# Larger first transfers on one queue, earlier statistics of x, and another order of the first scores

**Profile.** The page is one execution under the profiler, slowest core; times in us unless marked ns, Lnnn a source line. Parts: engine busy times, 40 slices in busy tenths (PEclk is TensorE's granted clock), DMA queues, the critical chain, the costliest instruction groups (busy, mean ns, idle before and its releaser), DMA issues.

```text
span 49.7 us, 979 instructions; the slowest of 8 cores (48.7 to 49.8 us)
## 1 busy us (share of the span) xinstructions
PE 44.6 (90%) x335; PEld 35.4 (71%) x335; DVE 31.3 (63%) x96; ACT 28.1 (56%) x52; POOL 35.7 (72%) x45
## 2 busy tenths in 40 slices
PE   0999999999999999999998989999999999999600
PEld 0999997888777555554623756688998999998200
DVE  2408842995999969991341685389989994730300
ACT  0654630796967887697584459399397634213000
POOL 5201468058998999999999999999999999900000
PEclk9999999999999999999999999999999999999999
DMA  0299698999999999997982000000000000000020
GB/s 0 26 298 275 156 182 255 362 309 298 327 308 366 325 337 349 338 300 219 288 288 105 0 7 0 0 0 0 0 0 0 0 7 0 0 0 0 0 86 20
DMA packets 2596, 7.25 MB, mean 146 GB/s; under 512 B 416, under 2 KB 1568, under 8 KB 2464
## 3 DMA queue, kind: packets, MB, share of 16 engines
q1 hardware_dynamic: 2304, 6.94, 46.6%
q10 hardware_dynamic: 288, 0.26, 1.6%
HBM read 7.07 MB, written 0.13 MB: 145 GB/s over the span
## 4 chain that ended last, share of the span: by engine, by line
PE 51%; POOL 32%; issue 5%; DVE 3%; ACT 3%; POOLq 0%; DVEq 0%; ACTq 0%
PE ST L687 14%; POOL wgu_lo L353 13%; POOL wgu_hi L349 7%; PE S L890 5%; PE S L898 4%; PE S L900 4%; PE S L899 4%; POOL rounded L318 3%; PE MR L934 3%; PE MR L929 3%; PE MR L928 3%; PE MR L930 3%; PE ST L914 3%; POOL q L308 2%; POOL rounded L304 2%
## 5 line engine op out<-in xcount | busy, mean ns | idle before, releaser
L353 POOL TENSOR_TENSOR wgu_lo<-wgu,wgu_hi 128x512 fp32r<-128x512 f32 (+2 forms) x8 | 13.4, 1694 | 0.2
L535 DVE TENSOR_REDUCE S<-S 128x4 f32<-128x1024 f32 x8 | 9.8, 1225 | 1.7 <-PE S L691 1.7
L687 PE MATMUL ST<-idle 128*128 128x256 f32 x44 | 8.9, 374 | 1.2 <-DVE idle L501 1.2
L687 PEld LDWEIGHTS ST<-idle 128*128 128x128 f32 x44 | 8.1, 279 | 1.4 <-DVE idle L501 1.2
L422 ACT ACTIVATE probs<-ST 128x1024 f32<-128x1024 f32 x7 | 7.2, 1025 | 1.5 <-PE ST L696 1.3
L366 POOL TENSOR_TENSOR rounded<-wd,wd_hi 128x512 fp32r<-128x512 f32 (+2 forms) x4 | 6.7, 1717 | 0.0
L696 PE MATMUL ST<-rounded 32*128 32x256 f32 x32 | 4.0, 325 | 0.3
L898 PE MATMUL S<-wgu_hi,cT_hi 128*128 128x256 f32 (+1 forms) x12 | 4.1, 343 | 0.0
L762 PE MATMUL AV<-probs,vt 128*32 128x256 f32 x48 | 3.8, 390 | 0.1
L691 PE MATMUL S<-rounded 32*128 32x256 f32 x32 | 3.9, 321 | 0.0
L318 POOL TENSOR_TENSOR rounded<-q,rounded 128x256 fp32r<-128x256 f32 x3 | 2.2, 731 | 2.3 <-ACT rounded L411 2.0
(11 more groups left out here) (147 smaller groups left out, 103.1 us busy)
## 6 DMA issues: line engine op xcount, KB each, us to landing
wd<-wd_dram SPq DMA_DIRECT2D x1, 1792.0 KB, 20.0
wgu<-wgu_dram SPq DMA_DIRECT2D x2, 512.0 KB, 13.9
wgu<-wgu_dram SPq DMA_DIRECT2D x1, 960.0 KB, 10.6
wgu<-wgu_dram SPq DMA_DIRECT2D x1, 832.0 KB, 12.3
wgu<-wgu_dram SPq DMA_DIRECT2D x1, 712.0 KB, 8.3
ys<-ys_dram SPq DMA_DIRECT2D x1, 256.0 KB, 5.5
xs<-xs_dram SPq DMA_DIRECT2D x1, 256.0 KB, 6.6
cst<-consts_dram SPq DMA_DIRECT2D x1, 170.0 KB, 4.6
```

The source lines that it names most:

```text
L353: pool.tensor_tensor(wgu_lo[:, dst], wgu[:, part_columns(j, up)], wgu_hi[:, dst].bitcast(F32), ALU.subtract).then_inc(wgu_split, 1)
L535: dve.tensor_reduce(maxima_of(p), S[p % 2][:, :, :].rearrange("p h (c s) -> p (h c) s", s=L), AX.X, ALU.max, negate=True).then_inc(s_max, 1)
L687: pe.matmul(ST2[:, 0, 0:256], idle[:, 0:128], idle[:, :], start=True, stop=True)
```

**Old kernel.**

| | before |
|---|---|
| time, median of 3 (lowest, highest) | 51.79 us (51.69, 52.02) |
| the profiled execution's own time | 51.66 us |
| its span, slowest core | 49.8 us |
| spans of the 8 cores | 48.7 to 49.8 us |
| granted TensorE clock of the cores | 0.995 to 1.000 |
| busy, share of the span: PE, DVE, ACT, POOL | 90%, 63%, 56%, 72% |
| DMA traffic of the core | 7.25 MB |

**Task.**

```python
# x, ctx_2048: (8, 128, 256) fp32; 16 heads of 8 channels; 8 experts, the best 2 of 2 of 4 groups
def _L0_xattn_ref(qkv, y):
    ...
    q = qkv.reshape(bs * N_HEADS, ch, length)
    k = v = y.reshape(bs * N_HEADS, ch, -1)
    weight = jnp.einsum('bct,bcs->bts', q * scale, k * scale)
    weight = jax.nn.softmax(weight.astype(jnp.float32), axis=-1).astype(weight.dtype)
    a = jnp.einsum('bts,bcs->bct', weight, v)
    return a.reshape(bs, -1, length)
...
x = x + jnp.tanh(g_xattn[0]) * _L0_xattn_ref(_layernorm(x, axis=-1), ctx_2048)
x = x + jnp.tanh(g_ffn[0]) * _L0_ffn_ref(_layernorm(x, axis=-1), L0_ffn_gate_weight, ...)
return x
```

**Change tried.**

- x's tokens, the rows and the selection matrix that spread the statistics, and the gates travel in one transfer (`early`), second on the queue; y0 moves from ScalarE's queue to the third place of SyncE's; group 1 of x and y is one transfer, groups 2 and 3 of both another, and the columns of y and x a third. Eleven loads ahead of the weights become seven.
- VectorE takes x's statistics by tokens ahead of group 0's queries and keys; the shift of `wrm` is computed on GpSimd, not on VectorE; `wmr` waits for `early`, not for the constants.
- ScalarE copies the identity after group 1's queries, takes group 2's keys after the first shifted queries, and the gates' tanh first of all.
- TensorE: 19 fillers, not 31, ahead of the first scores, the spread of the statistics ahead of them, and the scores of pair 2 ahead of the first shifted scores.

```diff
@@ -32,9 +32,11 @@
 M_HI, M_LO = 24, 25
 VCOL = 32
 
-C_ID, C_SEL, C_L4, C_L8, C_OWN = 0, 128, 256, 272, 336
-C_ALL = 340
-FILL_SHIFT = (0, 2, 3, 2, 1, 0, 0, 0)
+C_ID, C_L4, C_L8 = 0, 128, 144
+C_ALL = 208
+E_OWN, E_SEL, E_GATES = L, L + GROUPS, L + GROUPS + 128
+E_ALL = E_GATES + 2
+FILL_SHIFT = (0, 3, 2, 3, 1, 0, 0, 0)
 SHIFT_IN_AV = (0, 1, 3)
 
 
@@ -129,7 +130,9 @@
         cT = sb("cT", [128, TC, W])
         cT_hi = sb("cT_hi", [128, TC, W], F32R)
         cT_lo = sb("cT_lo", [128, TC, W], F32R)
-        xtok = sb("xtok", [W, L])
+        early = sb("early", [W, E_ALL])
+        xtok, own_rows, select = early[:, 0:L], early[:, E_OWN:E_OWN + GROUPS], early[:, E_SEL:E_SEL + 128]
+        gates = early[:, E_GATES:E_GATES + 2]
         x1 = sb("x1", [W, L])
 
         fst = sb("fst", [W, 6])
@@ -212,6 +215,12 @@
         def block_columns(j):
             return slice(weight_columns(j, 0), weight_columns(j, 1) + TC * BLOCKS[j])
 
+        def x_rows(g):
+            return xy1[:, 0, :] if g == 1 else xys[:, 0, g - 2, :]
+
+        def y_rows(g):
+            return xy1[:, 1, :] if g == 1 else xys[:, 1, g - 2, :]
+
         block = ctx.enter_context(nc.Block())
 
         def rows(i):
@@ -230,7 +239,7 @@
         tokens_of = (slice(0, 64), slice(64, 96), slice(96, 128))
         mean_tokens = (slice(0, 96), slice(96, 128))
         means = (S[1][:, 1, 0:96], AV[:, 0, 0:32])
-        input_means = AV[:, 1, W:2 * W]
+        input_means = MR[:, 1, 0:W]
         row_statistics = AV[:, 1, 0:2 * GROUPS]
         x1_bank = MR[:, 0, :]
         sc, gs_too, m8_too = MR[:, 0, 0:8], MR[:, 0, 8:12], MR[:, 0, 16:24]
@@ -267,14 +276,12 @@
         @block.sync
         def _(sp):
             sp.dma_start(x0[:, :], x0_dram).then_inc(x0_in, 16)
-            sp.dma_start(xtok[:, :], x).then_inc(x_in, 16)
+            sp.dma_start(early[:, :], early_dram).then_inc(x_in, 16)
+            sp.dma_start(y0[:, :], y0_dram).then_inc(y0_in, 16)
+            sp.dma_start(xy1[:, :, :], pair_dram).then_inc(xy1_in, 16)
             sp.dma_start(cst[:, :], consts).then_inc(const_in, 16)
-            sp.dma_start(xs[:, 0, :], xs_dram[:, 0, :]).then_inc(x1_in, 16)
-            sp.dma_start(ys[:, 1:, :], ys_dram[:, 1:, :]).then_inc(ys_in, 16)
-            sp.dma_start(xs[:, 1:, :], xs_dram[:, 1:, :]).then_inc(xs_in, 16)
-            sp.dma_start(gates[:, :], gates_in_dram.partition_broadcast(128)).then_inc(gates_in, 16)
-            sp.dma_start(vtok[:, :, :], yT).then_inc(v_in, 16)
-            sp.dma_start(xTsb[:, :, :], xT).then_inc(xT_in, 16)
+            sp.dma_start(xys[:, :, :, :], rows_dram).then_inc(xys_in, 16)
+            sp.dma_start(cols[:, :], cols_dram).then_inc(cols_in, 16)
             for j in range(NB):
                 sp.dma_start(wgu[:, block_columns(j)], wgu_dram[:, block_columns(j)]).then_inc(w_in[j], 16)
             sp.dma_start(wd[:, :, :], wd_dram).then_inc(wd_in, 16)
@@ -294,18 +301,19 @@
             pool.tensor_tensor(x0rs[:, :], x0ve[:, :], mhalf[:, :], ALU.pow).then_inc(x0_rstd, 1)
             pool.wait_ge(w_ve, 1)
             pool.tensor_tensor(wrm[:, 0:1], wve[:, :], mhalf[:, :], ALU.pow).then_inc(w_rstd, 1)
-            pool.wait_ge(const_in, 16)
+            pool.wait_ge(w_rstd, 1)
+            pool.tensor_scalar(wrm[:, 1:2], wrm[:, 0:1], wmv[:, 0:1], -1.0, ALU.mult, ALU.mult).then_inc(w_shift, 1)
+            pool.wait_ge(x_in, 16)
             pool.wait_ge(w_shift, 1)
             pool.tensor_tensor(wmr[:, :, :], wrm[:, :].unsqueeze(1).to_broadcast([W, GROUPS, 2]),
-                               cst[:, C_OWN:C_OWN + GROUPS].unsqueeze(2).to_broadcast([W, GROUPS, 2]),
-                               ALU.mult).then_inc(w_spread, 1)
+                               own_rows.unsqueeze(2).to_broadcast([W, GROUPS, 2]), ALU.mult).then_inc(w_spread, 1)
 
             def stacked_keys(g):
-                pool.tensor_tensor(ks[:, g, :], ys[:, g - 1, :], kn[:, g, :].bitcast(F32), ALU.add).then_inc(ks_ready[g], 1)
+                pool.tensor_tensor(ks[:, g, :], y_rows(g), kn[:, g, :].bitcast(F32), ALU.add).then_inc(ks_ready[g], 1)
 
             def normalised_queries(g):
                 pool.wait_ge(rows_done, 1)
-                pool.tensor_scalar(q[:, g, :], xs[:, g - 1, :], rows_rm[:, g, 0:1], rows_rm[:, g, 1:2],
+                pool.tensor_scalar(q[:, g, :], x_rows(g), rows_rm[:, g, 0:1], rows_rm[:, g, 1:2],
                                    ALU.mult, ALU.add).then_inc(q_done, 1)
 
             def scaled_queries(g):
@@ -317,20 +325,19 @@
                 pool.wait_ge(qn_done, g)
                 pool.tensor_tensor(qs[:, g, :], q[:, g, :], qn[:, g, :].bitcast(F32), ALU.add).then_inc(qs_ready[g], 1)
 
+            pool.wait_ge(xy1_in, 16)
+            pool.wait_ge(kn_done, 2)
+            stacked_keys(1)
+            pool.wait_ge(const_in, 16)
             pool.tensor_scalar(wdiag[:, :], ident, wmv[:, 0:1], float(L), ALU.mult, ALU.mult).then_inc(w_diag, 1)
-            pool.wait_ge(y1_in, 16)
-            pool.wait_ge(kn_done, 2)
-            pool.wait_ge(qs_ready[0], 1)
-            stacked_keys(1)
             stacked_queries(1)
-            pool.wait_ge(xs_in, 16)
+            pool.wait_ge(xys_in, 16)
             normalised_queries(2)
             scaled_queries(2)
             stacked_queries(2)
-            pool.wait_ge(ys_in, 16)
             pool.wait_ge(kn_done, 3)
             stacked_keys(2)
-            pool.wait_ge(v_in, 16)
+            pool.wait_ge(cols_in, 16)
             pool.wait_ge(gates_done, 1)
             pool.tensor_scalar(vt[:, :, :, 0:CH], vtok[:, :, :].rearrange("p c (h d) -> p c h d", d=CH),
                                tg[:, 0:1], 1.0, ALU.mult, ALU.mult).then_inc(vt_set, 1)
@@ -389,29 +395,28 @@
 
         @block.scalar
         def _(act):
-            act.dma_start(y0[:, :], y0_dram).then_inc(y0_in, 16)
-            act.dma_start(ys[:, 0, :], ys_dram[:, 0, :]).then_inc(y1_in, 16)
             act.wait_ge(zero_set, 1)
             act.activation(warm[:, :], zero[:, :], ACT.Exp)
+            act.wait_ge(x_in, 16)
+            act.activation(tg[:, :], gates, ACT.Tanh).then_inc(gates_done, 1)
             act.wait_ge(y0_in, 16)
             act.activation(kn[:, 0, :], y0[:, 0:L], ACT.Copy, scale=sgk).then_inc(kn_done, 1)
-            act.wait_ge(y1_in, 16)
-            act.activation(kn[:, 1, :], ys[:, 0, :], ACT.Copy, scale=sgk).then_inc(kn_done, 1)
             act.wait_ge(q0_done, 1)
             act.activation(qn[:, 0, :], q[:, 0, :], ACT.Copy, scale=sgq).then_inc(qn0_done, 1)
-            act.wait_ge(const_in, 16)
-            act.activation(identr[:, :], ident, ACT.Copy).then_inc(identr_set, 1)
+            act.wait_ge(xy1_in, 16)
+            act.activation(kn[:, 1, :], y_rows(1), ACT.Copy, scale=sgk).then_inc(kn_done, 1)
             act.wait_ge(rows_mm, 1)
             act.activation(rows_rm[:, :, :].rearrange("p g n -> p (g n)"), row_statistics, ACT.Copy).then_inc(rows_done, 1)
-            act.wait_ge(x1_in, 16)
             act.wait_ge(rows_done, 1)
-            act.activation(q[:, 1, :], xs[:, 0, :], ACT.Identity, scale=rows_rm[:, 1, 0:1],
+            act.activation(q[:, 1, :], x_rows(1), ACT.Identity, scale=rows_rm[:, 1, 0:1],
                            bias=rows_rm[:, 1, 1:2]).then_inc(q_done, 1)
             act.wait_ge(q_done, 1)
             act.activation(qn[:, 1, :], q[:, 1, :], ACT.Copy, scale=sgq).then_inc(qn_done, 1)
+            act.wait_ge(const_in, 16)
+            act.activation(identr[:, :], ident, ACT.Copy).then_inc(identr_set, 1)
 
             def scaled_keys(g):
-                act.activation(kn[:, g, :], ys[:, g - 1, :], ACT.Copy, scale=sgk).then_inc(kn_done, 1)
+                act.activation(kn[:, g, :], y_rows(g), ACT.Copy, scale=sgk).then_inc(kn_done, 1)
 
             def shifted_queries(p):
                 act.wait_ge(m_t, p + 1)
@@ -426,15 +431,13 @@
                 act.wait_ge(st_mm, p + 1)
                 act.activation(probs[:, 2 * p:2 * p + 2, c, :], ST2[:, :, L * c:L * c + L], ACT.Exp).then_inc(exp_done, 1)
 
-            act.wait_ge(ys_in, 16)
-            scaled_keys(2)
-            shifted_queries(0)
             act.wait_ge(xmean_mm, 1)
             act.activation(xmean[:, :], input_means, ACT.Copy).then_inc(xmean_sb, 1)
+            shifted_queries(0)
+            act.wait_ge(xys_in, 16)
+            scaled_keys(2)
             exponentials(0)
             shifted_queries(1)
-            act.wait_ge(gates_in, 16)
-            act.activation(tg[:, :], gates[:, :], ACT.Tanh).then_inc(gates_done, 1)
             scaled_keys(3)
             exponentials(1)
             shifted_queries(2)
@@ -509,22 +512,21 @@
             dve.bn_aggr(x0mv[:, :], x0st[:, :]).then_inc(x0_mv, 1)
             dve.wait_ge(x0_mv, 1)
             dve.tensor_scalar(x0ve[:, :], x0mv[:, 1:2], EPS, float(CH), ALU.add, ALU.mult).then_inc(x0_ve, 1)
-            dve.wait_ge(y0_in, 16)
-            dve.wait_ge(kn_done, 1)
```

(89 more changed lines are left out.)

**Predicted.** The prediction took a sequence through all engines as the bound: third maxima 1.6 us earlier, less 0.3 us for new queue waits and ScalarE's exponentials, a gain of 1.3 us to 50.5 us, range 49.8 to 51.8 us.

**Effect.** New time over old: 1.1835, so slower.

The changed kernel took 62.25 us (median of 4; 61.27 to 63.05), the kernel before 51.91 us (median of 4; 51.69 to 52.76). The ratio is 1.1835 (95% interval 1.1739 to 1.1931). Some executions, of the kernel before too, had a whole die at a lower clock all through; the ratios leave them out, which is why a ratio can differ from that of the medians.

What follows compares the result with a forecast made beforehand.

Steps and rivals of the forecast that it cites:

- The fillers as a delay of 1.1 us that can be taken out: TensorE ahead of the first scores: they wait about 1.1 us for fillers; with 19 they should start near 6.8 us.
- The way in which it could turn out slower: TensorE keeps 436 ns per filler; short matmuls between eight exponentials cost 0.3 us more each: 52.9 us; all slower outcomes 0.11.
- All of "slower": Whole kernel: the outcome of being slower by over 1%, chance 0.11.
- x's statistics 0.4 us earlier, row statistics copied near 7.2 us, 1.8 us earlier: VectorE's start on x, before at 5.02 us, moves about 0.4 us; ScalarE's copy, before at 9.00 us, moves 1.8 us.
- The third maxima 1.6 us earlier, and the rest of the kernel with it: VectorE's third maxima come near 10.45 us, not 12.05, at a step of 1.55 us; the rest keeps its length.
- the forecast gain of 1.3 us: Whole kernel: 50.5 us, 1.3 us less than before; chance 0.75 of faster by over 1%.

**Why the prediction was wrong.**

The prediction was 50.5 us (49.8 to 51.8) and 0.75 for faster; the kernel took 62.25 us. The main cause is TensorE's clock: on some of the eight cores TensorE ran the whole attention part, or a large part of it, at 1.2 and not 2.4 GHz, because the change leaves it too little to do in the first 10 us. There are two such places: the filler matmuls ahead of the first scores, cut from 31 to 19, and a wait of about 1 us ahead of the input means, which the new order opens. Each place alone is costly. The kernel before with nothing changed but the cut to 19 took 62.31 us against 51.72 us. The changed kernel with its 31 fillers back but the second place open took 59.66 us, with only the second place filled, by 8 more fillers, 55.07 us; these stand right ahead of the attention part, and the clock was up behind them on cores that the thin front had left slow. With both filled no core was long, and it took 52.43 us at best (the kernel before beside it 51.67 us at best; ratio 1.017).

- **The fillers as a delay of 1.1 us that can be taken out.** This is the step that failed. The prediction read 31 fillers that end at 7.86 us and queries that are ready at 6.78 us, and counted the difference as gain. First, the fillers hold the clock. With 19 of them TensorE has waits of 0.2 to 1.0 us between 4 and 7 us and, on three cores, a hole of over 1 us near 9 us; its clock stays at or falls to 1.2 GHz, at other moments on each core, and the chip waits for the slowest of eight. In two executions of the changed kernel (61.27 and 61.41 us) 6 of 16 cores took 58.6 us or more. Second, the delay was read from the slowest core and stands on only one other. In the profile of the kernel before, the first scores waited 1.0 and 0.8 us behind the last stacked queries on two cores, and about 0.15 us on the other six. In the changed kernel they began at 6.8 to 7.7 us, before at 6.7 to 7.8. Core 0 before, the queries and the first scores:

```profile
7.15 0.43 DVE L525 TENSOR_TENSOR rounded<-q,rounded 128x256 fp32r<-128x256 f32 x1 [0.30 <-ACT rounded L401]
...
7.72 0.50 PE L691 MATMUL S<-rounded 32*128 32x256 f32 x4
```

- **The way in which it could turn out slower.** The mechanism was named, fewer fillers and gaps keeping TensorE at its slow pace, but its size and its chance were wrong: 0.3 us per pair of heads was put in, 2.4 us in all, for 52.9 us. Measured, the seven steps from the first pair's exponentials to the last pair's took 20.68 us on a core at half clock and 13.10 us on one at full clock: 7.6 us more, 1.08 us per step, and the start was 0.9 us later. The whole chain of a pair is TensorE's, not one group of short matmuls: in a late pair, queries turned, maxima turned, shifted scores and the product with the values take 0.51, 0.32, 0.72 and 1.01 us at half clock and 0.31, 0.22, 0.50 and 0.57 us at full clock. All of "slower" got 0.11, though no row of the profile before spoke for the clock being safe.
- **x's statistics 0.4 us earlier, row statistics copied near 7.2 us, 1.8 us earlier.** Right in direction, and too large for the copy. x's statistics started at 3.7 to 4.5 us over the cores, before at 4.4 to 5.8, more than the 0.4 us; the copy came at 7.2 to 8.0 us, before at 7.9 to 9.0, some 1 us earlier. What the sum left out is y0: behind x on one queue, ScalarE's first copy of the keys began at 5.2 to 5.9 us, before at 3.4 to 4.1. And the copy of the row statistics stands behind group 1's keys, which began only at 6.8 to 7.6 us, when their transfer had landed.
- **The third maxima 1.6 us earlier, and the rest of the kernel with it.** The direction was right, the consequence was not. On a core with the full clock (both places filled) the third maxima came at 11.11 us, 0.87 us earlier than on the same core before, but its first exponentials at 11.64 against 11.74 and its last at 24.72 against 24.93 us. The first maxima were ready at 9.63 us, before at 9.95, but TensorE turned them only from 10.30, before from 10.39: the 12 fillers, the input means and five more fillers stand ahead of them. The scores of pair 2, moved ahead of the first shifted scores, cost nothing: from the maxima turned to the shifted scores it is 0.80 us, before 0.81. And from there the chain that ended last runs through TensorE's matmuls of each pair, and through VectorE's maxima only once. This comparison is of one core; over the cores that kept the full clock with only the 31 fillers put back into the changed kernel the median span was 49.3 us (28 spans) against 49.6 us before (56 spans), a gain of 0.3 us, and the slowest such core of each execution ended at 49.6 to 50.0 us, before at 49.8 to 50.0. So little was to be had: the forecast gain of 1.3 us was about 0.3 us for a typical core and nothing for the slowest.

ScalarE's exponentials in the attention part on that core, both places filled (first and last pair), then before:

```profile
11.64 1.03 ACT L427 ACTIVATE probs<-ST 128x1024 f32<-128x1024 f32 x1 [0.20 <-PE ST L698]
...
24.72 1.09 ACT L432 ACTIVATE probs<-ST 128x512 f32<-128x512 f32 x2 [0.68 <-PE ST L698]
```

```profile
11.74 1.03 ACT L422 ACTIVATE probs<-ST 128x1024 f32<-128x1024 f32 x1 [0.44 <-PE ST L696]
...
24.93 1.09 ACT L427 ACTIVATE probs<-ST 128x512 f32<-128x512 f32 x2 [0.68 <-PE ST L696]
```

Why the kernel with both places filled is still 1.7% slower was only read from its trace. On two of its cores x's statistics began only at 5.0 and 5.3 us, and the 8 additional fillers stand in the way once the rest is ready: on the first of them the first exponentials came at 12.74 us, and on the same core at 12.12 us with only the 31 fillers put back, though the row statistics were copied 0.16 us later there. How much each part of the regrouping gives was not tried.

**What to carry to other kernels.**

A filler matmul is not idle time to be trimmed: before cutting some, look at how long TensorE would then wait between 0 and 10 us, on the core whose data lands last, and fill each wait, those that a new order of another engine opens too. Judge such a change on all eight cores and by the duration of one matmul form on each, since three cores here ended at 49.9 us while three took 59.0 us. Read the wait that a change is to remove on all eight cores too: the 1.0 us here stood on the slowest core and was 0.15 us on six of eight. And when work ahead of a periodic part is moved up, ask first which engine sets the period: 0.87 us won at the maxima were 0.2 us at the last exponentials.

**What the runs showed of the hardware that was not expected.**

- A core that is at 1.2 GHz when the attention part begins can stay there for 25 us with PE busy 8.00 of 8 us. With four matmuls on zeros in one pair's shift the clock came up at 22 to 24 us on all six such cores of one execution; without them it came up near 22 and 24 us on two and near 36 us on three.
- The fall can come well behind the hole, and the hole's length doesn't decide it. With 31 fillers, the hole ended at 9.22 us and matmuls ran at full pace to 11 us; from 12 us on the granted clock was 0.50. That hole was 1.04 us; another core of the same execution had one of 1.12 us and kept its full pace through the attention part.
- The same program loses the clock on different cores at different moments: in one execution of the changed kernel two cores were at 0.50 by 9 us and back before 12, three fell by 10 us and came back near 22 or 36 us, and three had no fast matmul at all in the first 8 us.
- The granted clock in the records was 1.000 for a core whose matmuls took 634 ns in place of 379: its matmuls came back to full pace near 36 us, and the record stayed at 1.000 through that too.
